# Two of sixteen transposing transfers issued by the sync engine in place of ScalarE

**Profiler page.** One profiled execution on the slowest core, in us unless ns is written; L12 is line 12 of the kernel. 1 busy time (PEld: TensorE's weight loads), 2 busy tenths in 40 slices (PEclk: granted clock), 3 DMA queues, 4 the chain that ended last, 5 costly groups with the idle time before them and its releaser, 6 DMA issues.

```text
span 971.6 us, 11749 instructions
## 1 busy us (share of the span) xinstructions
PE 930.9 (96%) x4856; PEld 434.7 (45%) x4856; DVE 524.1 (54%) x940; ACT 243.2 (25%) x164; POOL 129.1 (13%) x146
## 2 busy tenths in 40 slices
PE   0999999999999799999999999999999999999998
PEld 0445544544444344444444444444444444444443
DVE  5778774888886976937444533515235152431111
ACT  3866766424532221201111101101010110100000
POOL 0000000560000000024313323030220302000000
PEclk9999999999999899999999999999999999999999
DMA  7997888997486521247795846545455653433110
GB/s 294 398 337 270 306 273 255 324 411 263 138 152 154 120 75 44 66 149 212 195 223 189 222 142 163 148 175 133 147 153 149 187 137 120 97 68 77 49 43 32
DMA packets 129688, 172.27 MB, mean 177 GB/s; under 512 B 76144, under 2 KB 78192, under 8 KB 123376
## 3 DMA queue, kind: packets, MB, share of 16 engines
q1 hardware_dynamic: 56016, 121.39, 38.5%
q10 hardware_dynamic: 66336, 16.78, 9.7%
q0 software_dynamic: 7296, 33.56, 9.7%
HBM read 104.60 MB, written 50.33 MB: 159 GB/s over the span
## 4 chain that ended last, share of the span: by engine, by line
PE 83%; DVE 6%; DMA 5%; ACT 3%; issue 2%; ACTq 2%; SPq 0%; DVEq 0%
PE acc L1146 22%; PE acc L1145 22%; PE acc L1147 22%; PE acc L1109 14%; ACTq L526 2%; DMA x_scratch<-resid 1%; DMA yT<-full 1%; DMA W<-in_x 1%; DMA yT<-rows 1%; ACT full L451 1%; DVE bn L718 1%; PE tpA L1079 1%; PE psC L1102 1%; PE tpB L1079 1%; DVE W L800 1%
## 5 line engine op out<-in xcount | busy, mean ns | idle before, releaser
L1145 PE MATMUL acc<-W,yT 128*128 128x512 f16 x1024 | 388.6, 379 | 0.0
L1146 PE MATMUL acc<-W,yT 128*128 128x512 f16 x1024 | 388.6, 379 | 0.0
L1147 PE MATMUL acc<-W,yT 128*128 128x512 f16 x1024 | 388.4, 379 | 0.0
L1109 PE MATMUL acc<-W 128*128 128x512 f16 x1024 | 229.6, 381 | 0.8 <-ACT W L468 0.8
L1014 DVE SCALAR_TENSOR_TENSOR resid<-acc,drv,resid 128x512 f32<-128x512 f32 x64 | 48.1, 752 | 305.2 <-PE acc L1147 304.4
L1147 PEld LDWEIGHTS acc<-W,yT 128*128 128x128 f16 x1024 | 100.3, 98 | 121.1 <-issue 0.6
L1145 PEld LDWEIGHTS acc<-W,yT 128*128 128x128 f16 x1024 | 100.3, 98 | 120.9 <-issue 0.6
L1146 PEld LDWEIGHTS acc<-W,yT 128*128 128x128 f16 x1024 | 100.3, 98 | 120.7 <-issue 0.3
L1109 PEld LDWEIGHTS acc<-W 128*128 128x128 f16 x1024 | 98.1, 98 | 118.7 <-issue 6.6
L451 ACT ACTIVATE full<-yT,par,drv 128x2048 int16<-128x2048 f32 x32 | 66.7, 2091 | 21.7 <-DVE W L696 14.1
L518 ACT ACTIVATE rows<-full,small 128x2048 f16<-128x2048 f32 x6 | 23.2, 3868 | 191.0 <-DMA yT<-rows 141.9
(11 more groups left out here) (136 smaller groups left out, 592.5 us busy)
## 6 DMA issues: line engine op xcount, KB each, us to landing
yT<-in_ctx SPq DMA_DIRECT2D x32, 1024.0 KB, 8.4
W<-in_x SPq DMA_DIRECT2D x16, 1024.0 KB, 11.1
x_scratch<-resid SPq DMA_DIRECT2D x64, 256.0 KB, 4.6
resid<-x_scratch SPq DMA_DIRECT2D x64, 256.0 KB, 4.0
out<-resid SPq DMA_DIRECT2D x64, 256.0 KB, 2.5
full<-x_scratch SPq DMA_DIRECT2D x6, 1024.0 KB, 7.7
scratch<-in_x POOLq DMA_DIRECT2D x24, 256.0 KB, 3.6
scratch<-x_scratch SPq DMA_DIRECT2D x6, 1024.0 KB, 7.4
```

What stands on the lines that cost most here:

```text
L1109: last = nc.tensor.matmul(acc[i][:, :], u1T_rows(s // NC, r, None)[:, t * P:(t + 1) * P], u2[:, s % 2, t, :], start=(t == 0), stop=(t == T ...
L1145: nc.tensor.matmul(acc[bank][:, :], yh, wh, start=(t == 0), stop=False)
L1146: nc.tensor.matmul(acc[bank][:, :], yh, wl, start=False, stop=False)
L1147: last = nc.tensor.matmul(acc[bank][:, :], yl, wh, start=False, stop=(t == T - 1))
```

**Old kernel.**

| what | value |
|---|---|
| median of 3 runs | 974.37 us (965.81 to 974.53) |
| the profiled execution, its time | 973.42 us |
| the profiled execution, its span | 971.6 us |
| TensorE matmul (PE) busy | 930.9 us, 96% |
| VectorE (DVE) busy | 524.1 us, 54% |
| ScalarE (ACT) busy | 243.2 us, 25% |
| GpSimd (POOL) busy | 129.1 us, 13% |
| share of the ending chain in ScalarE's issue of line 526 (ACTq) | 2% |

**Reference program.**

```python
def fake_quant(v, s, z):
    q = clip(round(v / s + z), 0.0, 255.0)
    return (q - z) * s

# stage 1
x = x + matmul(fake_quant(layernorm(x), s1, z1), fake_quant(ctx, s2, z2))
# stage 2
w = unpack_3bit(weight_q3) / 7.0 * (2.0 * norm) - norm      # per group of 32
x = x + einsum("bsi,oi->bso", layernorm(x), w) + bias
```

**Change tried.** The transposing transfers of row tiles 2 and 3 of the first four are no longer issued by ScalarE. SP issues them: the one of row tile 2 after the first three residual loads of stage 2, the one of row tile 3 after the store of the first output tile and the loads of chunk 2's packed weights. The waits ahead of them, the buffers and the bytes are the same.

```diff
+            def transpose_y0(i):
+                sp.wait_ge(yl_ready, i + 1)
+                sp.wait_ge(yT_ready, 16 * i)
+                sp.dma_start(yT[:, i].rearrange("p a t m -> p (a t) m"),
+                             y_parts(0, i).rearrange("p a n -> p (a n)"), transpose=True).then_inc(yT_ready, 16)
+
             for n in range(I - 1):
                 load_resid2(n)
+            transpose_y0(I - 2)
             for n, (y, c) in enumerate(OUT_TILES):
...
                 store_out(n)
                 if (y, c) == (0, 0):
                     load_weights(2)
+                    transpose_y0(I - 1)
...
             weights_prep(1)
             y_high(0, 3)
-            transpose_y(0, 2)
...
                     weights_high(c * UNITS + u, c, 2 * u, unit_buffers(c)[1][:, u % 2])
-                    if (c, u) == (1, 2):
-                        transpose_y(0, I - 1)
```

**Effect.** Change in run time: -0.55%.

The changed kernel takes 964.42 us, the median of 20 runs (963.15 to 966.75), against 971.68 us for the kernel before, also 20 runs (964.84 to 974.93). The ratio is 0.9945, 95% interval [0.9926, 0.9965]: a small gain that is clear of the noise. The spread shrinks too, from 10.1 to 3.6 us.

A forecast was written before the change was run, and what follows sets the result against it. TensorE was taken to bound the kernel; 5.7 us of gap, 0.5 us of a second wait and 2.7 us of lowered clock made 8.9 us, less 1.5 us taken back, so 974.4 less 7.4 gave 967 us, range 961 to 973.

The forecast's parts named there:

- TensorE's one real gap near 324 us: After stage 2's third output tile, about 324 to 330 us: TensorE waits 5.7 us for VectorE's weights_in(2); predicted to close.
- the second issue: ScalarE's issue of row tile 3's transfer, 5.84 us; said to cost VectorE less than 1 us of 7.4 us waited.
- the lowered clock: TensorE's granted clock at 0.73 in the window after the gap, counted as 2.7 us (27% of 10 us).
- row tile 3's transfer landing late: SP issues near 314 us, landing between 323 and 329; TensorE wants it near 326; 1.5 us taken back.
- The way to a slower kernel: Both transfers queue behind SP's loads, land over 15 us late; TensorE waits at lowered clock, near 985 us; slower: chance 0.07.
- the start of the sum: The time of the kernel before, 974.4 us, from which the forecast took 7.4 us.

**Why the prediction was right.**

**The main cause.** The kernel became faster because ScalarE no longer issues row tile 2's transposing transfer at the time at which SP issues the bias and residual loads of stage 2. In the three profiled runs in which ScalarE's issue began behind SP's bias load or less than 0.1 us ahead of it, the issue held ScalarE about 10.6 us; `weights_high` then came 6.8 us late, VectorE waited for it, `weights_in(2)` was late, TensorE waited 3.9 to 5.7 us for it, and its next matmuls ran at a lowered clock. Moving this one transfer alone to SP gave 964.04 us with all 12 runs below 965 us. Leaving both transfers on ScalarE and merely making SP's loads wait until the issue was over gave 964.21 us with all 11 runs below 967 us; the issue took 5.19 us in its profiled run. Holding ScalarE with dummy activations in the changed kernel brought 970.89 us back.

**The bound and the chain.** The prediction said that TensorE's one real gap near 324 us goes back through VectorE to ScalarE's issue of row tile 2, and that the second issue costs under 1 us. That was right: after the change TensorE has no gap there. With row tile 2's transfer alone moved, the second issue still held ScalarE 4.73 us, but VectorE did not wait for it, and the time, 964.04 us, is that of the whole change; moving row tile 3's transfer alone gave a ratio of 0.9989 [0.9959, 1.0018].

**The sum.** Forecast were 8.9 us out of the profiled run (5.7 and 0.5 us of gap, 2.7 us of clock). Between the two traces TensorE's path through that stretch became 9.3 us shorter; less the 6.2 us of gap, that leaves 3.1 us for the clock. The forecast counted the lowered clock in one window, from 330 us on; it was low from TensorE's first work after the gap, at 329.11 us.

**What was taken back.** The prediction kept 1.5 us for row tile 3's transfer landing late. It was issued at 313.31 us (314 was forecast), landed at 322.4 us (323 to 329 was forecast), and TensorE wanted it at 326.03 us, so nothing was lost. The way to a slower kernel, in which both transfers land more than 15 us late behind SP's loads, did not occur; row tile 2's landed after 10.8 us and row tile 3's after 9.1 us. SP was held 8.66 us by the first issue, and from 265 to 345 us no wait goes back to SP.

**Where the forecast was lucky.** Forecast were 967 us, and 964.42 us were measured. The 2.6 us between them come from the start of the sum, the median of three runs, 974.4 us, which lay 2.7 us above the median of 20, 971.68 us. The forecast gain of 7.4 us agrees with the measured 7.26 us between the medians, but not for its reasons. It took the 10.59 us of one trace as the length of that issue in every run, and it took back 1.5 us that were not lost. In fact the kernel before has two groups of runs, 44 of 71 with a median of 972.28 us and 27 with 965.08 us. Against the upper group the change is worth about 8 us, the profiled difference, against the lower under 1 us, and the median of the kernel before moves with the mixture: 971.68, 967.64 and 971.29 us in three sets. In the one trace of a lower run (row tile 2 issued by ScalarE, row tile 3 by SP), the issue took 5.25 us and TensorE waited 0.4 us.

**How thin the margin is.** After the change VectorE's conversion of chunk 2's bytes ends at 324.51 us, and TensorE's transposes of them start at 324.69 us. VectorE was given just enough. Two of the 20 runs, 966.74 and 966.75 us, have a mean granted clock of 0.998 where the others have 1.0, which may be a small gap left there; neither was profiled.

**Issue time beside transfer time.** What the change saves is an engine's time to issue, not the time of the transfer. The Trainium skill, page "DMA: Bandwidth & Descriptors", section "Issuing engines are not separate DMA queues", says that starting DMAs from several engines saves only the sequencer's time to start them, usually small beside the transfer. The first half agrees with these runs: what was saved is ScalarE's time, and the landing did not matter. The second half does not hold here: in all profiled runs the issues of the first four row tiles' transfers took 4.65 to 10.60 us, and the transfers landed 8.7 to 16.4 us after the start of the issue.

**Left open.** That the order of ScalarE's issue and SP's loads decides how long the issue takes fits every trace, but no run changed that order with the loads still beside the issue. In the five traces with that issue on ScalarE it was long where the transfer before it had landed after 13.5 to 14.4 us and the issue began with or behind SP's bias load, and short where that transfer had landed after 12.2 us and the issue came 1.65 us ahead, or ahead of loads made to wait. An added wait of ScalarE for the end of stage 1 was meant to bring the two together, but it was already met when the issue came, and five of its 12 runs still lay at 964.42 to 967.32 us. Why the earlier transfer lands sooner in some runs is not known, and no run of the lower group of the kernel before was profiled.

**What to carry to other kernels.**

Count the issue of a transposing transfer as work of the engine that issues it, and compare it with the next thing that engine owes to others; move it to an engine whose next work can wait, or keep other bulk loads out of the moment of issue, which was worth as much here with one added wait. When runs of a kernel spread over more than a few tenths of a per cent, sort them before trusting one trace: a trace belongs to one of the groups, and a sum taken from it is worth only that group's share. When transposing transfers are split over two engines, keep each waiting for the one before, as this change does: the Trainium skill, page "DMA: Bandwidth & Descriptors", section "Silent corruption: two transposing streams in flight at once", warns that two in flight from different queues can spoil each other's data; no run here shows it.

**What the hardware showed that was not expected.**

One and the same issue, the same bytes from ScalarE, took 5.19 and 5.25 us in two runs and 10.58 to 10.60 us in three. Landing did not follow the issue: with 5.25 us of issue the transfer landed after 16.4 us, with 10.59 us after 12.7 us. In the run with the short issue and the loads in their usual place, SP paid instead: its three residual loads took 3.56 us to issue and landed after 13.8 us, its bias load after 15.1 us. In the three runs with the long issue and in those where SP made the transfer, the residual loads took 1.40 to 1.88 us to issue; with the long issue they landed after 7.7 to 8.0 us, and the bias load after 5.8 to 6.3 us.

The granted clock fell after gaps of a few us. In the first trace of the kernel before, TensorE had been idle for 5.7 us until 329.11 us (windows: us, each engine's busy, PEclk, DMA share, GB/s):

```profile
329.00:333.00 4.00, 3.40 (x26) 3.03 (x27) 3.97 (x5) 0.40 (x1) 0.00 (x0) 0.50 0.00 0
336.00:340.00 4.00, 4.00 (x21) 1.81 (x19) 3.96 (x5) 2.40 (x4) 0.00 (x0) 1.00 0.19 69
```

From 329 to 333 us the granted clock is 0.50, the lower of its two levels (1.2 and 2.4 GHz), and from 336 us 1.00, the higher; the 0.73 of the window from 330 to 340 us mixes the two. It was 0.50 as well after the gaps of 4.8 us (328 to 330 us), of 3.9 us (328 to 332 us) and, with ScalarE held by dummy activations, of only 1.8 us (326 to 328 us). In the run with a wait of 0.4 us it stayed at 1.00.
